# Replacing an adding scatter by plain scatters and loads of partial sums in an attention and mixture-of-experts kernel

**Profiler page.** The page is one execution under the profiler, slowest core; times in us unless marked ns, Lnnn a source line. Parts: engine busy times, 40 slices in busy tenths (PEclk is TensorE's granted clock), DMA queues, the critical chain, the costliest instruction groups (busy, mean ns, idle before and its releaser), DMA issues.

```text
span 2290.2 us, 74751 instructions
## 1 busy us (share of the span) xinstructions
PE 2062.4 (90%) x20273; PEld 1415.8 (62%) x20274; DVE 1447.5 (63%) x4262; ACT 1487.7 (65%) x3558; POOL 1551.7 (68%) x2117
## 2 busy tenths in 40 slices
PE   3889999999999999999998999999876999999996
PEld 3555666666666666666665666666545877767774
DVE  3567777777777777777777777777742433333332
ACT  2567777787777777777877777887643444444442
POOL 4345667676666666676676667677454888888887
PEclk8789999999999999999999999999978999999998
DMA  4676666666666666666666666666427888878885
GB/s 125 184 209 198 188 185 189 188 198 184 178 189 188 196 188 183 195 194 182 189 197 185 186 184 197 192 194 195 141 68 168 138 141 134 135 120 138 138 139 80
DMA packets 600683, 389.34 MB, mean 170 GB/s; under 512 B 435104, under 2 KB 558112, under 8 KB 600096
## 3 DMA queue, kind: packets, MB, share of 16 engines
q1 hardware_dynamic: 545696, 319.65, 51.1%
q0 software_dynamic: 53760, 67.70, 16.7%
q10 hardware_dynamic: 1152, 1.07, 0.2%
HBM read 196.84 MB, written 193.53 MB: 170 GB/s over the span
## 4 chain that ended last, share of the span: by engine, by line
PE 34%; SPq 26%; DMA 19%; issue 10%; DVE 6%; POOL 3%; ACT 1%; POOLq 0%; ACTq 0%; DVEq 0%
SPq L362 13%; DMA stacks<-mxT 8%; SPq L369 8%; PE mx_ps L726 6%; PE mx_ps L476 5%; DMA out<-stacks 4%; DMA stacks<-rows_dram 3%; PE o_ps L509 3%; PE ms_ps L537 3%; DMA stack_dram<-kp 3%; PE ms_ps L739 2%; SPq L377 2%; PE ms_ps L558 2%; PE st_ps L718 2%; DVE mx L921 2%
## 5 line engine op out<-in xcount | busy, mean ns | idle before, releaser
L921 DVE TENSOR_REDUCE mx<-mx_ps 128x4 f32<-128x512 f32 x1024 | 695.3, 686 | 366.1 <-PE mx_ps L476 361.3
L783 ACT ACTIVATE prob<-st_ps 128x512 f32<-128x512 f32 x1024 | 606.3, 596 | 325.2 <-PE st_ps L469 311.4
L1288 POOL DMA_INDIRECT out<-stacks x288 | 450.0, 1563 | 118.6 <-DVE stacks L1111 61.6
L476 PE MATMUL mx_ps<-stacks 48*128 48x128 bf16 x4096 | 400.3, 222 | 112.1 <-DMA stacks<-mxT 90.2
L476 PEld LDWEIGHTS mx_ps<-stacks 48*128 48x128 bf16 x4096 | 233.9, 96 | 270.9 <-issue 146.3
L469 PE MATMUL st_ps<-stacks 50*128 50x128 bf16 x4096 | 398.7, 221 | 0.0
L509 PE MATMUL o_ps<-prob,v_sb 128*32 128x256 f32 x4096 | 336.3, 401 | 1.1 <-ACT oT L774 0.8
L726 PE MATMUL mx_ps<-w_gu_sb,prob 128*128 x1152 | 307.6, 390 | 0.0
L1234 POOL DMA_INDIRECT rows_dram<-rowt,posi x256 | 257.3, 1005 | 67.6 <-issue 63.7
L1105 DVE TENSOR_TENSOR prob<-prob,mx_ps 128x128 f32<-128x128 f32 x288 | 82.9, 288 | 342.0 <-ACT prob L867 339.3
L469 PEld LDWEIGHTS st_ps<-stacks 50*128 50x128 bf16 x4096 | 231.6, 95 | 2.4 <-issue 1.5
(11 more groups left out here) (179 smaller groups left out, 4443.0 us busy)
## 6 DMA issues: line engine op xcount, KB each, us to landing
stacks<-stack_dram SPq DMA_DIRECT2D x512, 192.0 KB
stacks<-rows_dram SPq DMA_DIRECT2D x288, 130.0 KB, 3.1
stack_dram<-kp SPq DMA_DIRECT2D x128, 256.0 KB, 2.8
stack_dram<-qp SPq DMA_DIRECT2D x64, 384.0 KB
x_in<-in_x SPq DMA_DIRECT2D x64, 256.0 KB
c_in<-in_ctxT SPq DMA_DIRECT2D x64, 256.0 KB, 2.7
stack_dram<-qp SPq DMA_DIRECT2D x64, 256.0 KB
stack_dram<-kp SPq DMA_DIRECT2D x128, 128.0 KB, 2.6
```

Source lines behind the costliest of these rows:

```text
L476: return pe.matmul(mx_ps[k % 2][:, i * P:(i + 1) * P], q_st[p][64 * h:64 * h + ROWS, u, j, :], k_st[p][64 * h:64 * h + ROWS, u, j, :], sta ...
L783: nc.scalar.activation(prob[k % 4][:, :], st_ps[k % 2][:, :], ACT.Exp, scale=float(HALF) ** -0.5).then_inc(a_exp, 1)
L921: v.tensor_reduce(mx[:, u, c * CHUNK:(c + 1) * CHUNK], mx_ps[k % 2][:, :].rearrange("p (c n) -> p c n", c=CHUNK), AX.X, ALU.max).then_inc( ...
L1288: g.indirect_dma_start(out_rows, bass.IndirectOffsetOnAxis(ap=row.bitcast(U32)[:, C_TOK:C_TOK + 1], axis=0), row[:, 0:D], None, bounds_che ...
```

**Old kernel.**

| | before |
|---|---|
| median of 3 runs | 2272.8 us (2265.36 to 2279.95) |
| the profiled execution: its time, its span | 2291.97 us, 2290.2 us |
| TensorE matmul busy | 2062.4 us (90%) |
| GpSimd busy | 1551.7 us (68%) |
| ScalarE, VectorE busy | 1487.7 us (65%), 1447.5 us (63%) |
| mean granted TensorE clock | 0.959 of full speed |
| HBM read, written | 196.84 MB, 193.53 MB |

**Reference program.**

```python
x = x + cross_attention(ctx, layernorm(x))
h = layernorm(x)                              # 16384 rows of 256
shared = silu(h @ ws_gate) * (h @ ws_up) @ ws_down
topk_w, topk_idx = top_k(sigmoid(h @ gate_w.T), 2)
topk_w = 2.5 * topk_w / topk_w.sum(-1)
routed = sum over the two choices of topk_w * ((silu(h @ w_gate[e]) * (h @ w_up[e])) @ w_down[e])
out = x + routed + shared
```

**Patch.** In the attention stage the base no longer goes to the output: GpSimd scatters it to the row's place in a buffer ordered as the first choices' buckets (`base_dram`), one step later than SyncE stored it. A row carries the place of its second choice in a further column (`C_NEXT`), for which VectorE gains a small reduction per step. In the experts' stage SyncE also loads a tile of partial sums, four tiles ahead, beside the tile of rows, which it now loads ten tiles ahead: from `base_dram` for first choices, from `sums_dram` for second ones. VectorE adds the weighted result to it. GpSimd scatters the sum plainly, first choices to the rows' second places in `sums_dram`, second choices to the output. The loads of sums for second choices wait for all scatters of first choices. Padding rows are written to the two new buffers too, 16 by GpSimd ahead of its tiles, 16 more by SyncE beside those of second choices, now one expert per tile.

```diff
+    sums_dram = nc.dram_tensor("sums_dram", (N_FIRST, D), F32, kind="Internal").ap()
+    base_dram = nc.dram_tensor("base_dram", (N_FIRST, D), F32, kind="Internal").ap()
...
-        tok = [stacks[:, i * RW:(i + 1) * RW] for i in range(RING)]
+        part = [stacks[:, i * ROOM:i * ROOM + D] for i in range(RING)]
+        tok = [stacks[:, i * ROOM + D:(i + 1) * ROOM] for i in range(RING)]
...
-        first, lo, hi, end = -4, 4, NS - 6, NS + 2
+        first, lo, hi, end = -4, 4, NS - 6, NS + 3
...
# SyncE, attention step
-                if r.is_in(0, NS):
-                    wait(sp, g_base, 1, r, 1)
-                    sp.dma_start(out_g[bass.ds(r.idx(), 1)].rearrange("g p u d -> (g p) u d"),
-                                 base_t[p][:, :, :]).then_inc(d_out[p], 16)
...
# SyncE, tile
-                t = j.plus(8)
+                t = j.plus(10)
                 if t.is_in(0, N_ALL):
-                    if t.k is None and t.off == RING:
-                        pad_rows(sp, 1, 0, E)
+                    if t.k is None and RING <= t.off < RING + E:
+                        pad_rows(sp, 1, t.off - RING, t.off - RING + 1, ((rows_dram[1], no_row[:, :]), (sums_dram, no_row[:, 0:D])))
                     if t.k is None and t.off == NT:
-                        sp.wait_ge(d_pad[1], 16 * E)
+                        sp.wait_ge(d_pad[1], 16 * 2 * E)
                     wait_par(sp, d_eo, 16, t.plus(-RING))
                     r = load(sp, row_tab[0:1, bass.ds(t.idx(), 1)], N_FIRST - P)
                     sp.dma_start(tok[t.off % RING][:, :],
                                  rows_dram[t.off // NT][bass.ds(r, P), :]).then_inc(d_row[t.off % RING], 16)
+                t = j.plus(4)
+                if t.is_in(0, N_ALL):
+                    if t.k is None and t.off == 0:
+                        sp.wait_ge(d_padb, 16 * E)
+                    if t.k is None and t.off == NT:
+                        for i in range(RING):
+                            sp.wait_ge(d_eo[i], 16 * (NT // RING))
+                    r = load(sp, row_tab[0:1, bass.ds(t.idx(), 1)], N_FIRST - P)
+                    sp.dma_start(part[t.off % RING][:, :],
+                                 (base_dram, sums_dram)[t.off // NT][bass.ds(r, P), :]).then_inc(d_part[t.off % RING], 16)
...
# VectorE, attention step
+                    v.tensor_reduce(rowt[s.par()].bitcast(U32)[:, :, C_NEXT], hotp[:, :, 1, :], AX.X, ALU.add,
+                                    apply_absolute_value=True).then_inc(v_next, 1)
...
# VectorE, tile
-                    row, weight = tok[t.off % RING], C_W + t.off // NT
-                    v.tensor_scalar(row[:, 0:D], eo_ps[t.off % 2][:, 0:D], row[:, weight:weight + 1], None,
-                                    ALU.mult).then_inc(v_res, 1)
+                    wait_par(dve, d_part, 16, t)
+                    sums, weight = part[t.off % RING], tok[t.off % RING][:, C_W + t.off // NT:C_W + t.off // NT + 1]
+                    v.scalar_tensor_tensor(sums, eo_ps[t.off % 2][:, 0:D], weight, sums, ALU.mult,
+                                           ALU.add).then_inc(v_res, 1)
...
# GpSimd, attention step
-                wait_par(gp, d_out, 16, s.plus(-2))
+                wait_par(gp, d_scat, SCAT, s.plus(-2))
...
+            def scatter_base(s, u):
+
+                p = s.par()
+                g.indirect_dma_start(base_dram[:, :], bass.IndirectOffsetOnAxis(ap=posi[p][:, u, 0:1], axis=0),
+                                     base_t[p][:, u, :], None).then_inc(d_scat[p], 16)
...
                 if do_b:
                     first_maxima(b)
+                if it.plus(-3).is_in(0, NS):
+                    wait(gp, g_base, 1, it.plus(-3), 1)
+                    for u in range(2):
+                        scatter_base(it.plus(-3), u)
                 if do_d:
                     norm_terms(d, mv2, nb2, ve2, v_s2, g_ve2, g_r2, g_nb2)
...
# GpSimd, ahead of its tiles
-            for i in range(2):
-                gp.wait_ge(d_out[i], 16 * (NS // 2))
+            gp.wait_ge(v_pad, 1)
+            for e in range(E):
+                r = load(gp, pad_tab[0:1, e:e + 1], N_FIRST - P)
+                g.dma_start(base_dram[bass.ds(r, P), :], no_row[:, 0:D]).then_inc(d_padb, 16)
...
# GpSimd, tile
-                    if t.k is None and t.off == NT:
-                        for i in range(RING):
-                            gp.wait_ge(d_eo[i], 16 * (NT // RING))
-                    row = tok[t.off % RING]
+                    sums, row = part[t.off % RING], tok[t.off % RING].bitcast(U32)
                     wait(gp, v_res, 1, t, 1)
-                    g.indirect_dma_start(out_rows, bass.IndirectOffsetOnAxis(
-                        ap=row.bitcast(U32)[:, C_TOK:C_TOK + 1], axis=0), row[:, 0:D], None,
-                        bounds_check=T - 1, oob_is_err=False, compute_op=ALU.add).then_inc(d_eo[t.off % RING], 16)
+                    if t.off < NT:
+                        g.indirect_dma_start(sums_dram[:, :], bass.IndirectOffsetOnAxis(
+                            ap=row[:, C_NEXT:C_NEXT + 1], axis=0), sums, None,
+                            bounds_check=N_FIRST - 1, oob_is_err=False).then_inc(d_eo[t.off % RING], 16)
+                    else:
+                        g.indirect_dma_start(out_rows, bass.IndirectOffsetOnAxis(
+                            ap=row[:, C_TOK:C_TOK + 1], axis=0), sums, None,
+                            bounds_check=T - 1, oob_is_err=False).then_inc(d_eo[t.off % RING], 16)
```

More of the change, by code:

```diff
@@ L82, in program @@
     RW = D + 4
-    C_W, C_TOK = D, D + 2
+    C_W, C_TOK, C_NEXT = D, D + 2, D + 3
+    ROOM = D + RW
+    NOWHERE = 1 << 22
     RING = 16
-    assert NS % 2 == 0 and NB >= 28 and E == 16 and NT % 16 == 0 and E // 2 * REG < 1 << 24 and DK == 2
+    assert NS % 2 == 0 and NB >= 28 and E == 16 and NT % 16 == 0 and N_FIRST < NOWHERE and DK == 2
     assert HALF * SHH == P and HID == P and 2 * NT <= 512 and 4 * E <= 64
@@ L90, in program @@
     rows_dram = [nc.dram_tensor(f"rows_dram{k}", (N_FIRST, RW), F32, kind="Internal").ap() for k in range(TOPK)]
-    out_g = out.rearrange("(g u) p d -> g p u d", u=2)
+    sums_dram = nc.dram_tensor("sums_dram", (N_FIRST, D), F32, kind="Internal").ap()
+    base_dram = nc.dram_tensor("base_dram", (N_FIRST, D), F32, kind="Internal").ap()
     out_rows = out.rearrange("b p d -> (b p) d")
@@ L115, in program @@
         gw_sb = sb("gw_sb", [P, DK, E])
-        stacks = sb("stacks", [P, max(4 * SHH * SW // 2, RING * RW)])
-        tok = [stacks[:, i * RW:(i + 1) * RW] for i in range(RING)]
+        stacks = sb("stacks", [P, max(4 * SHH * SW // 2, RING * ROOM)])
+        part = [stacks[:, i * ROOM:i * ROOM + D] for i in range(RING)]
+        tok = [stacks[:, i * ROOM + D:(i + 1) * ROOM] for i in range(RING)]
         def stack(n):
@@ L229, in program @@
         d_scat = [sem(f"d_scat{i}") for i in range(2)]
+        d_padb = sem("d_padb")
         d_pad = [sem(f"d_pad{k}") for k in range(TOPK)]
-        d_out = [sem(f"d_out{i}") for i in range(2)]
         d_row = [sem(f"d_row{i}") for i in range(RING)]
+        d_part = [sem(f"d_part{i}") for i in range(RING)]
         d_eo = [sem(f"d_eo{i}") for i in range(RING)]
@@ L248, in program @@
         v_bs, v_rl, v_cb, v_b1, v_b2, v_lam = sem("v_bs"), sem("v_rl"), sem("v_cb"), sem("v_b1"), sem("v_b2"), sem("v_lam")
-        v_rt, v_hot, v_pf, v_pos = sem("v_rt"), sem("v_hot"), sem("v_pf"), sem("v_pos")
+        v_rt, v_hot, v_pf, v_pos, v_next = sem("v_rt"), sem("v_hot"), sem("v_pf"), sem("v_pos"), sem("v_next")
         g_set, a_qb, g_qs, g_kr, a_kb, g_ks = (sem("g_set"), sem("a_qb"), sem("g_qs"), sem("g_kr"), sem("a_kb"),
@@ L256, in program @@
         passed = sem("passed")
-        SETUP = 30
+        SETUP = 29
         N_W = 10
@@ L263, in program @@
         MR = 2 * 16
-        SCAT = 4 * 16
+        SCAT = 6 * 16
         TAB_COUNT, TAB_TILES, TAB_PAST = 3, 7, 15
         RT = 10
-        first, lo, hi, end = -4, 4, NS - 6, NS + 2
+        first, lo, hi, end = -4, 4, NS - 6, NS + 3
         def wait(eng, sem, inc, s, j=0, last=None, plain=False):
@@ L309, in program @@
         MID = NT - 16, NT + 16
-        LAST = MID[1] + (N_ALL - 8 - MID[1]) // 16 * 16
+        LAST = MID[1] + (N_ALL - 10 - MID[1]) // 16 * 16
         def tiles(eng, body):
-            for j in range(-8, 16):
+            for j in range(-10, 32):
                 body(Step(None, j))
-            with eng.Fori(0, (MID[0] - 16) // 16) as k:
+            with eng.Fori(0, (MID[0] - 32) // 16) as k:
                 for off in range(16):
-                    body(Step(k, 16 + off, 16))
+                    body(Step(k, 32 + off, 16))
             for j in range(*MID):
@@ L329, in load, with pad_rows @@
                                   skip_runtime_bounds_check_because="VectorE clamps the tables' entries")
-        def pad_rows(eng, k, lo, hi):
+        def pad_rows(eng, k, lo, hi, pads):
             for e in range(k * E + lo, k * E + hi):
```

(19 more changed lines are left out.)

**After the run.** Change in run time: +3.4%.

| | before | after |
|---|---|---|
| median of 10 runs each, measured together | 2272.63 us (2265.03 to 2283.96) | 2351.28 us (2341.37 to 2381.17) |
| ratio, 95% interval | 1 | 1.0341 (1.0310 to 1.0372) |
| the profiled execution: its time, its span | 2291.97 us, 2290.2 us | 2382.51 us, 2380.8 us |
| GpSimd busy | 1551.7 us | 1524.0 us |
| HBM read, written | 196.84 MB, 193.53 MB | 234.59 MB, 197.72 MB |

What follows compares the result with a forecast made beforehand. The prediction took GpSimd's adding scatters to bound the experts' stage, TensorE close behind. Saving 39 us, less 8 (midpoint), 5 (padding) and 5 (attention stage), gave 21 us faster; it stated 2248 us, range 2208 to 2285.

Steps and rivals of the forecast that it cites:

- the term of 5 us: Attention stage: GpSimd gains two scatters a step (2.0 us of some 26), SyncE loses a store; 64 steps lose 5 us.
- at 64 us: Attention stage: half the added scatters' time delays next splits and residuals, 64 us for 5, 2311 us; over 1% slower: 0.14.
- 39 us gained: Experts' stage: 288 tiles at 1.74 us each in place of 1.875 us save 39 us.
- 13 given back: Experts' stage: about 8 us lost at the midpoint and 5 us for padding at the stage's start.
- GpSimd falls to 1.3 us a tile and TensorE sets the pace: Experts' stage: plain scatters (1005 ns against 1563) cut GpSimd from 1.875 to about 1.3 us a tile; TensorE then limits.
- GpSimd bounds the stage before: Experts' stage before the change: GpSimd limits at 1.875 us a tile, 1.56 us of it scatter, mostly waiting for its own issue.
- 1.50 us a tile in place of 1.58: Experts' stage, transfer engines: two loads and a plain scatter take 1.50 us, load and add 1.58; no new limit.
- The tile at 1.74 us: Experts' stage: the pace expected after the change, with TensorE, 1.78 us busy a tile before, as the limit.
- The midpoint's 8 us: Experts' stage, midpoint: the sums' loads wait for the last first-choice scatter to land, then a load; about 8 us lost.
- The 5 us for padding at the stage's start: Start of the experts' stage: padding costs 5 us.

**Why the prediction was wrong.**

Forecast were 2248 us (the terms add up to 21 us less, which from 2272.8 gives 2252); measured were 2351 us, 79 more than before, a ratio of 1.0341 (1.0310 to 1.0372). The main causes are two, one in each stage: a wait on a shared semaphore in the attention stage, and SyncE's instructions in the experts' stage.

**The attention stage, forecast 5 us longer, was 57 us longer in the traces, and by estimate 49 us at the medians.** The step that failed is the term of 5 us: it priced the two added base scatters of a step as GpSimd's issue time and as a store that SyncE loses, and failed to follow their landing. They were counted on the semaphore of the row scatters, and ScalarE waits on that semaphore before it overwrites the rows that were scattered two steps earlier. The row scatters of two steps before are long done, but the base scatters of that step are issued only one step later, a few us before ScalarE wants to write: it stood 80 us over the run until they landed, and TensorE, which transposes its rows, behind it. With a semaphore of their own for the base scatters, and nothing else changed, the kernel took 2321.29 us, 1.0182 of before (1.0147 to 1.0217): about 36 us came back. What the scatters cost beyond the shared count is about 19 us, some 10 to 28 by the intervals: with that count split and SyncE's reads thinned, storing the base by SyncE instead of scattering it (which leaves it out of the result) took the ratio from 0.9986 (0.9960 to 1.0013) to 0.9903 (0.9877 to 0.9930). No trace shows where those 19 us lie. The prediction did name this stage as where it could go wrong, at 64 us, by GpSimd's issue delaying the splits and residuals. That size came near the measured one by luck; the larger part was another wait.

**The experts' stage and the changeover ahead of it, forecast 26 us shorter together (39 us gained, 13 given back), were 30 us longer: 25 us in the stage and 5 ahead of it.** The step that failed is "GpSimd falls to 1.3 us a tile and TensorE sets the pace" at 1.74 us. GpSimd's scatter did fall, from 1563 to 984 ns, and it did stop being the limit; but SyncE set the pace, at 1.88 us a tile. Only GpSimd, TensorE and the transfer engines were asked who comes next, and SyncE was not, though the change doubles its work per tile: two table reads of 0.27 us and two issues of 0.33 us, with waits and address arithmetic between them, recur every 1.8 to 1.9 us, and during 16 of the first tiles two padding writes come on top. In the chain of waits from 1850 to 2200 us 33% were SyncE's table reads and 41% its two issues. Two runs show it. With the table read once for both loads wherever the register could be kept, and every transfer as before, the stage fell from 587 to 535 us and the time to 2308.12 us, 1.0116 of before (1.0042 to 1.0191). With the padding writes alone moved to ScalarE the stage fell from 587 to 566 us. They are where it exceeds the 562 of before: the 50 us in which SyncE issued them held 16 tiles against 25, and with ScalarE issuing them 27. On the whole time this last effect is smaller than that run's interval, 1.0218 to 1.0374; it rests on the trace.

**That GpSimd bounds the stage before was read too strongly.** The prediction called GpSimd's wait for VectorE small, but 61.6 of 118.6 us are more than half of its idle time. In the chain of waits of the kernel before from 1850 to 2200 us (second trace) its scatters have 5.1%, their landings 16.3%, the landings of tile loads 12.8% and TensorE's four lines 45.8%:

```profile
by line: PE mx_ps L726 24.5%; DMA out<-stacks 16.3%; issue 14.5%; DMA stacks<-rows_dram 12.8%; PE ms_ps L739 10.0%; PE st_ps L718 8.8%; POOL out L1288 5.1%; PE o_ps L734 2.5%; DVE stacks L1111 1.6%; SPq L328 1.2%; DVE prob L1105 1.2%; ACT p
```

So the wait that ended last was seldom for GpSimd's own instructions: by this chain it was TensorE's work, or the landing of a scatter and then of the load into the freed buffer. The forecast gain was there all the same: once the semaphore was split and SyncE relieved of table reads and padding writes, the stage took 518 us in place of 563.

**The two causes add up.** With the split semaphore and the single read together the time was 2271.96 us, 0.9986 of before (0.9960 to 1.0013), and with the padding writes moved as well 2263.88 us, 0.9936 (0.9904 to 0.9968), which overlaps it.

**What was right.** The transfer engines were no new limit: forecast were 1.50 us a tile in place of 1.58, and their busy share fell from 0.83 to 0.67 over the same stretch, with loads landing in 2.4 us in place of 3.2. The tile at 1.74 us was about right for TensorE: with the read shared and the semaphore split, TensorE led the chain of waits, and from 2150 to 2240 us 90 us held 483 TensorE instructions, at nine a tile 53.7 tiles of 1.68 us. With the padding writes moved as well, where SyncE led again, the same 90 us held 444, tiles of 1.82 us. The midpoint's 8 us were about right: SyncE stands there for 6.3 us between two issues (start us, us, what; second trace of the changed kernel), and TensorE executed 67 instructions from 2080 to 2100 us, 7.4 tiles where 1.88 us a tile makes 10.6, about 6 us lost:

```profile
2081.21 0.33 SPq L452 DMA_DIRECT2D stacks<-rows_dram  x1
2087.87 0.33 SPq L462 DMA_DIRECT2D stacks<-sums_dram  x1
```

The 5 us for padding at the stage's start were right in size: the changeover, from the last score matmul to the first tile, grew from 60.8 to 66.1 us. That the padding is what took them is not shown: with the base stored by SyncE and the same 16 writes still made it was 62.7 us, so a part may be the last base scatters.

The Trainium skill, "DMA: Bandwidth & Descriptors", section "Issuing engines are not separate DMA queues", says that transfers started on several engines share the same transfer engines, and that spreading the issue saves only the sequencer's time, which is usually small beside the transfer. The first half agrees with these traces: with the padding writes issued by ScalarE the same engines were busy to 0.90, and tile loads took 3.5 us to land in place of 2.1. In the second this case is the exception: the sequencer's time was the limit, and taking two issues a tile off SyncE raised 16 tiles in 50 us to 27.

**What to carry to other kernels.**

When a change takes work off the limiting engine, ask for the next limit among the queues that issue transfers too: count their instructions per tile (register loads, waits, issues) and set the sum beside the other engines' time, since the profile's busy shares leave them out. When a transfer is added to an existing semaphore, go through every wait on that semaphore, and ask for each whether the waiter needs the new transfer and how shortly before it the transfer is issued. A transfer that nobody needs for a long time should not stand in a count that somebody needs soon.

**What the hardware showed that was not expected.**

A plain scatter of 128 rows with a bounds check took GpSimd about as long (mean 985 and 984 ns, median 983) as the ones without (mean 998 and 1024 ns, median 972); the adding one took 1563 ns. Loads and plain scatters at 203 GB/s, in the 90 us of the changed kernel shown above, kept the transfer engines busy to 0.69, where one load and an adding scatter a tile had kept them busy to 0.83 at 133 GB/s. By the queues' shares an adding scatter held them for 1.01 us (53.9% of 440 us over 235), a plain one for 0.32 us (16.5% of 500 us over 255), so adding cost them three times as much for as many rows.
